# A four-layer network on one core: router softmax before the gates, four rank comparisons before the decay sums, inverse after the last comparison, and two stages reordered

**Trace summary.** How to read it: one execution, slowest core, us unless ns; L and a number is a source line. 1 busy time by engine, 2 the same in 40 slices (tenths; PEclk the granted TensorE clock), 3 DMA queues, 4 the chain that set the end, 5 groups by cost and what they waited for, 6 DMA issues and landing times. The chain is left out here.

```text
span 636.2 us, 10166 instructions
## 1 busy us (share of the span) xinstructions
PE 542.6 (85%) x3552; PEld 426.4 (67%) x3552; DVE 456.5 (72%) x797; ACT 393.3 (62%) x771; POOL 378.3 (59%) x296
## 2 busy tenths in 40 slices
PE   5999966587787878888798988898899998989997
PEld 2444565476575767566675856798688986776776
DVE  6799799999999998897273887443333576648662
ACT  4679799869979987455369774513211234747670
POOL 0578779989999996487550930474910671224530
PEclk9999679799899899999899998999999999999999
DMA  5035054345676650200070010430611210000002
GB/s 130 4 75 116 12 120 105 83 109 130 135 138 132 134 119 2 76 0 2 13 201 14 2 11 8 99 106 32 187 32 40 69 34 2 2 1 0 2 1 67
DMA packets 45820, 40.46 MB, mean 64 GB/s; under 512 B 12183, under 2 KB 32585, under 8 KB 45770
## 3 DMA queue, kind: packets, MB, share of 16 engines
q1 hardware_dynamic: 44746, 37.71, 25.1%
q0 software_dynamic: 1024, 2.10, 1.1%
HBM read 33.70 MB, written 6.09 MB: 63 GB/s over the span
## 5 line engine op out<-in xcount | busy, mean ns | idle before, releaser
L435 PE MATMUL bank<-all_ident,l0s_ring 128*128 128x128 f32 x512 | 71.9, 288 | 19.2 <-POOL l0s_ring L731 19.1
L435 PEld LDWEIGHTS bank<-all_ident,l0s_ring 128*128 128x128 f32 x512 | 60.8, 148 | 28.2 <-POOL l0s_ring L731 25.7
L860 DVE TENSOR_TENSOR_SCAN l0s_ring<-l_XM,l0s_ring,bank 128x512 f32<-128x512 f32 x62 | 74.7, 1255 | 1.8 <-PE bank L415 1.8
L731 POOL TENSOR_TENSOR l0s_ring<-l0s_ring,all_XF 128x1024 f32<-128x1024 f32 x31 | 66.3, 2158 | 8.7 <-issue 4.8
L415 PE MATMUL bank<-all_ident,all_XNT 128*128 128x128 f32 x312 | 50.5, 303 | 23.2 <-DVE l0s_ring L860 18.4
L731 POOL TENSOR_TENSOR l0s_ring<-l0s_ring,l0s_c_rest 128x1024 f32<-128x1024 f32 x32 | 65.4, 2066 | 6.2 <-DVE l0s_ring L860 3.5
L607 ACT ACTIVATE all_XNT<-l_wraw,l_wins 128x256 f32<-128x256 f32 x156 | 66.2, 498 | 0.5 <-PE bank L415 0.4
L860 DVE TENSOR_TENSOR_SCAN l0s_ring<-bank,l0s_ring 128x512 f32<-128x512 f32 x50 | 60.2, 1244 | 4.0 <-POOL l0s_ring L721 2.4
L415 PEld LDWEIGHTS bank<-all_ident,all_XNT 128*128 128x128 f32 x312 | 38.9, 155 | 30.6 <-issue 15.7
L586 ACT ACTIVATE l_XM<-l_DT,l_negA 128x512 f32<-128x512 f32 x78 | 50.8, 712 | 0.6 <-DVE l0s_ring L860 0.6
L721 POOL TENSOR_TENSOR l0s_ring<-l_DTU,l0s_b_all 128x1024 f32<-128x1024 f32 x20 | 40.2, 2009 | 0.0
(11 more groups left out here) (441 smaller groups left out, 1511.2 us busy)
## 6 DMA issues: line engine op xcount, KB each, us to landing
l0s_c_rest<-bc_rows SPq DMA_DIRECT2D x16, 512.0 KB, 5.4
all_XF<-bc_rows SPq DMA_DIRECT2D x16, 512.0 KB, 5.3
l0s_b_all<-bc_rows SPq DMA_DIRECT2D x20, 256.0 KB, 6.1
l_wall<-in_L_ffn_W SPq DMA_DIRECT2D x14, 256.0 KB, 4.7
all_X<-in_L_attn_x SPq DMA_DIRECT2D x4, 256.0 KB, 3.4
gx<-l1m_TD SPq DMA_DIRECT2D x1, 1024.0 KB, 5.2
gy<-l1m_TD SPq DMA_DIRECT2D x1, 1024.0 KB, 8.6
out<-all_X SPq DMA_DIRECT2D x4, 256.0 KB, 3.1
```

Source lines behind the costliest of these rows:

```text
L435: last = nc.tensor.matmul(y_of(k, j), hc[n % CRING][:, j, bass.ts(k, P)], S.ident[:, :], start=False, stop=(n % DS == DS - 1 and k % 2 == ...
L731: nc.gpsimd.tensor_tensor(hc[n % CRING][:, :, :], h(n)[:, :, :], wide(c_wide[p % HRING][:, n % 2, :]), ALU.mult).then_inc(hc_ready, 1)
L860: nc.vector.tensor_tensor_scan(h(n)[:, j, :], factor, added, before, ALU.mult, ALU.add).then_inc(h_ready, 1)
```

**Timings so far.**

| what | value |
| --- | --- |
| median of 3 runs | 640.13 us (639.52 to 640.41) |
| profiled execution, its time | 638.06 us |
| its span in the profile | 636.2 us |
| PE busy | 542.6 us, 85% |
| DVE busy | 456.5 us, 72% |
| ACT busy | 393.3 us, 62% |
| POOL busy | 378.3 us, 59% |
| layer 0's last stage ends | about 312 us |
| keys, gates, queries of layer 1 | about 319 to 339 us |
| triangle, comparisons, inverse | about 352 to 406 us |
| three levels of joining | 409.8 to 443 us |

**Computes.**

```python
def fp4_linear(x, w):                        # layer 0, feed-forward
    return einsum(fp4_quant_dequant(x), fp4_quant_dequant(w))
y0 = fp4_linear(silu(fp4_linear(x, w_gate)) * fp4_linear(x, w_up), w_down)

q, k, v = x @ Wq + bq, x @ Wk + bk, x @ Wv + bv          # layer 1, mixer
k = k / max(norm(k), 1e-12)
alpha, beta, gate = sigmoid(x @ Wa + ba), sigmoid(x @ Wb + bb), sigmoid(x @ Wg + bg)
S = S @ (alpha * (I - beta * k k^T)) + beta * v k^T      # per token, 256 steps
o = (q @ S) * gate
...
probs = softmax(tokens @ router_w.T)                     # layer 1, feed-forward
top1_idx, top1_prob = argmax(probs), max(probs)
order = lexsort((-top1_prob, top1_idx))                  # rank inside the expert
keep = rank < ceil(T / E * 1.25)                         # else expert 0
out = sum_e where(final_e == e, relu(tokens @ W1[e] + b1[e]) @ W2[e] + b2[e], 0)
```

**Change tried.** In layer 0's last stage PE turns a unit after the first of two gate and up projections instead of after both, ACT's silus are split in the same way, and the cast of the next layers' weights is six small instructions in units 1 to 6 instead of one in unit 2. In the first stage of layer 1 the weights are loaded in another order with a semaphore for each group, the layer norm goes by blocks of four tiles instead of eight, the router's exponential comes before the sigmoids (with a small exponential ahead of it), the probabilities are spread and copied between the gates, and the expert bias, the decay sums and the turned and spread probabilities use other banks. Three comparisons come before the reduction of the squared keys, a fourth behind the decay logarithms; the others follow the decay sums. The inverse comes in one piece behind the last comparison, with two additions of expert 0 (`vector_out`) around it. Three fillers of PE (`keep_clock`) are gone and one is shorter. The arithmetic is the same.

```diff
-    def scalar_cast(self, act):
+    def scalar_cast(self, act, n):
         act.wait_ge(self.loaded, 48 * len(self.layers))
-        self.nc.scalar.activation(self.wf[:, :, :, :, :], self.raw[:, :, :, :, :], ACT.Copy).then_inc(self.cast, 1)
+        self.nc.scalar.activation(self.wf[:, n // 3, n % 3, :, :], self.raw[:, n // 3, n % 3, :, :], ACT.Copy).then_inc(self.cast, 1)
 
     def tensor(self, pe, n):
-        pe.wait_ge(self.cast, 1)
+        pe.wait_ge(self.cast, n + 1)
...
-        def gate_up(u):
-            for t in range(u * UT, (u + 1) * UT):
+        def gate_up(u, ks=range(UT)):
+            for k in ks:
+                t = u * UT + k
...
                 down(u - 2)
             if u + 2 < NU:
-                gate_up(u + 2)
+                gate_up(u + 2, range(1))
             if 1 <= u <= NU:
                 turn(u - 1)
+            if u + 2 < NU:
+                gate_up(u + 2, range(1, UT))
             for n in W_AT.get(u, ()):
...
-                silus(v + 2)
+                silus(v + 2, range(1))
             if 1 <= v <= NU:
                 keep(v - 1)
-            if v == 2:
-                weights.scalar_cast(act)
+            if v + 2 < NU:
+                silus(v + 2, range(1, UT))
+            if 1 <= v <= len(FFN_LAYERS) * 3:
+                weights.scalar_cast(act, v - 1)
...
+    RANKS_FIRST = 4
...
-            def load(dst, src):
-                sp.dma_start(dst, src).then_inc(loaded, 16)
-            load(rw, W["L1_ffn_router_w"])
+            cols = (("k", 0, P), ("v", P, P), ("a", 2 * P, 1), ("b", 2 * P + 1, 1))
+            sp.dma_start(rw, W["L1_ffn_router_w"]).then_inc(rw_loaded, 16)
+            for n, c, width in cols:
+                sp.dma_start(wt[:, c:c + width], W["L1_attn_W" + n]).then_inc(wt_loaded, 16)
             sp.wait_ge(zeroed, 1)
-            c = 0
-            for n, width in (("k", P), ("v", P), ("a", 1), ("b", 1)):
-                load(wt[:, c:c + width], W["L1_attn_W" + n])
-                load(brow[0:1, c:c + width], row(W["L1_attn_b" + n]))
-                c += width
-            for i, n in enumerate("qg"):
-                load(wqg[:, i, :], W["L1_attn_W" + n])
-                load(bqg[:, i:i + 1], col(W["L1_attn_b" + n]))
+            for n, c, width in cols:
+                sp.dma_start(brow[0:1, c:c + width], row(W["L1_attn_b" + n])).then_inc(brow_loaded, 16)
+            for i, n in enumerate("gq"):
+                sp.dma_start(wqg[:, 1 - i, :], W["L1_attn_W" + n]).then_inc(qg_loaded, 16)
+                sp.dma_start(bqg[:, 1 - i:2 - i], col(W["L1_attn_b" + n])).then_inc(qg_loaded, 16)
...
-            keep_clock(nc, S, S.bank[5], 34)
-            pe.wait_ge(loaded, 16 * LOADS)
+            pe.wait_ge(rw_loaded, 16)
             nc.tensor.transpose(S.bank[7][:, 0:NE], rw, S.ident[0:NE, 0:NE]).then_inc(rw_turned, 1)
+            keep_clock(nc, S, S.bank[5], 26)
+            turn(0)
+            pe.wait_ge(brow_loaded, 64)
             nc.tensor.matmul(S.bank[6][:, 0:KVC], S.ones[0:1, :], brow[0:1, :], start=True, stop=True).then_inc(wide, 1)
-            turn(0)
+            pe.wait_ge(wt_loaded, 64)
+            pe.wait_ge(wt_ready, 1)
+            keys(0, 0, 2)
             turn(1)
-            pe.wait_ge(x_ready, NBLK)
-            pe.wait_ge(wt_ready, 1)
-            keys(0)
+            keys(0, 2, 4)
             turn(2)
             keys(1)
-            pe.wait_ge(E.zero_loaded, 80)
-            pe.wait_ge(bwide_ready, 1)
-            nc.tensor.transpose(bank_b[:, 0:NE * FE], brows, S.ident[0:NE * FE, 0:NE * FE]).then_inc(b_turned, 1)
             turn(3)
             keys(2)
-            pe.wait_ge(b_ready, 1)
+            pe.wait_ge(qg_loaded, 64)
+            pe.wait_ge(bwide_ready, 1)
             gates(0)
             keys(3)
-            for b in range(1, NBLK):
-                gates(b)
-            for b in range(NBLK):
+            pe.wait_ge(E.zero_loaded, 80)
+            nc.tensor.transpose(bank_b[:, 0:NE * FE], brows, S.ident[0:NE * FE, 0:NE * FE]).then_inc(b_turned, 1)
+            pe.wait_ge(b_ready, 1)
+            def queries(b):
                 pe.wait_ge(biased, CH - 3 + b)
                 nc.tensor.matmul(S.bank[b][:, :], wqg[:, 0, :], xcols(b), start=True, stop=True).then_inc(q_done, 1)
+
+            def spread_prob(b):
+                pe.wait_ge(probT_ready, 1)
+                if b >= 2:
+                    pe.wait_ge(prow_ready, b - 1)
+                for k in range(TPB):
+                    t = b * TPB + k
+                    last = nc.tensor.matmul(S.bank[4 + b % 2][:, bass.ts(k, P)], S.ident[:, t:t + 1].broadcast_to([P, P]), probT[:, :], start=True, stop=True)
+                last.then_inc(pr_done, 1)
+
+            def rank(j):
+                pe.wait_ge(ahead_ready, j + 1)
+                for i in range(CH):
+                    last = nc.tensor.matmul(bank_r[:, bass.ts(i, NE)], ahead[j % 2][:, bass.ts(i, P)], ohb[:, j, :],
+                                            start=(j == 0 and i == 0), stop=(j == CH - 1 and i == CH - 1))
+                last.then_inc(ranked, 1)
+
+            gates(1)
+            queries(0)
+            queries(1)
             pe.wait_ge(xf_ready, NBLK)
+            pe.wait_ge(prob_ready, 1)
+            nc.tensor.transpose(bank_pt[0:CH, 0:P], prob[:, :], S.ident[:, :]).then_inc(prob_turned, 1)
+            queries(2)
+            queries(3)
+            spread_prob(0)
+            spread_prob(1)
+            gates(2)
+            gates(3)
+            spread_prob(2)
+            spread_prob(3)
+            pe.wait_ge(prow_ready, NBLK)
             zero.tensor_up(pe, 0)
             zero.tensor_up(pe, 1)
             pe.wait_ge(gate_ready, NBLK)
-            pe.wait_ge(prob_ready, 1)
-            nc.tensor.transpose(bank_pt[0:CH, 0:P], prob[:, :], S.ident[:, :]).then_inc(prob_turned, 1)
+            pe.wait_ge(oh_ready, 1)
+            rank(0)
             zero.tensor_up(pe, 2)
-            pe.wait_ge(q_ready, NBLK)
-            pe.wait_ge(probT_ready, 1)
-            for b in range(NBLK):
-                for k in range(TPB):
-                    t = b * TPB + k
-                    last = nc.tensor.matmul(S.bank[b][:, bass.ts(k, P)], S.ident[:, t:t + 1].broadcast_to([P, P]), probT[:, :], start=True, stop=True)
-                last.then_inc(pr_done, 1)
+            rank(1)
             zero.tensor_up(pe, 3)
-            keep_clock(nc, S, bank_pt, 12)
             for t in range(2):
                 zero.tensor_out(pe, t)
+            rank(2)
             pe.wait_ge(made, 2)
+            pe.wait_ge(q_ready, NBLK)
             pe.wait_ge(la_ready, 1)
             nc.tensor.matmul(bank_g[:, 0:CH], upto[:, :], la, start=True, stop=True)
             nc.tensor.matmul(bank_g[:, CH:2 * CH], S.ones[:, :], la, start=True, stop=True).then_inc(g_done, 1)
             for t in range(2, TPB):
                 zero.tensor_out(pe, t)
-            pe.wait_ge(prow_ready, NBLK)
+            rank(3)
             pe.wait_ge(g_ready, 1)
             nc.tensor.transpose(bank_gt[0:CH, 0:P], g[:, :], S.ident[:, :]).then_inc(g_turned, 1)
             pe.wait_ge(gT_ready, 1)
             pe.wait_ge(e_ready, 2)
             pe.wait_ge(dif_ready, 1)
-            pe.wait_ge(oh_ready, 1)
             for j in range(CH):
                 if j < NBLK:
                     turn_rows(j)
                 if 1 <= j <= NBLK:
                     products(j - 1)
-                if j in (7, 10, 12, 13):
-                    pe.wait_ge(kt_ready, 2 * NBLK)
-                    keep_clock(nc, S, S.bank[0], 18 if j == 10 else 8)
-                pe.wait_ge(ahead_ready, j + 1)
-                for i in range(CH):
-                    last = nc.tensor.matmul(bank_r[:, bass.ts(i, NE)], ahead[j % 2][:, bass.ts(i, P)], ohb[:, j, :],
-                                            start=(j == 0 and i == 0), stop=(j == CH - 1 and i == CH - 1))
-                last.then_inc(ranked, 1)
+                if j < CH - RANKS_FIRST:
+                    rank(RANKS_FIRST + j)
...
-            for h in range(2):
-                act.wait_ge(moments_ready, h + 1)
-                nc.scalar.activation(sd[:, bass.ts(h, 8)], mv[:, bass.ts(h, 8), 1], ACT.Sqrt, bias=S.eps[:, 0:1]).then_inc(root_ready, 1)
-                act.wait_ge(shift_ready, h + 1)
-                normalise(2 * h)
-                if h:
-                    copy_x(1)
-                normalise(2 * h + 1)
-                if not h:
-                    copy_x(0)
+            for b in range(NBLK):
+                act.wait_ge(moments_ready, b + 1)
+                nc.scalar.activation(sd[:, quads(b)], mv[:, quads(b), 1], ACT.Sqrt, bias=S.eps[:, 0:1]).then_inc(root_ready, 1)
+                if b in (1, 3):
+                    copy_x(b // 2)
+                act.wait_ge(shift_ready, b + 1)
+                normalise(b)
             copy_x(2)
             copy_x(3)
-            act.wait_ge(loaded, 16 * LOADS)
-            for b in range(NBLK):
```

(115 more changed lines are left out.)

22 lines of the change are left out of this document (4 added, 18 removed).

**Outcome.** Change in run time: -0.43%.

The changed kernel takes 637.04 us (median of 19 runs, 633.78 to 643.62) against 639.58 us for the kernel before, measured along with it. The ratio is 0.9957 with a 95% interval of 0.9939 to 0.9976: it is faster, by 2.7 us going by the ratio (the medians are 2.5 us apart). One of the 19 runs, the one of 643.62 us, was in a slower state of the chip and is left out of the ratio. The profiled executions are 4.0 us apart, 632.2 us of span after 636.2. The other timed executions of the changed kernel spread over some 6 us, so one trace is not the median.

The account below looks back on a forecast made before the run. The prediction took the inverse to bound the kernel between 382.6 and 409.8 us. It summed 6.6 + 2 + 1 - 1.5 = 8.1 us of gain, so 632.0 us, between 627.5 and 636.5.

Parts of the forecast that it names:

- the inverse: Layer 1's inverse on VectorE: three comparisons and a wait for expert 0 leave it, taking 6.6 us off the path.
- layer 0: Layer 0's last stage, near GpSimd's pace with waits up to 1.51 us: turning earlier should give back 2 us.
- the norm and the loads: Start of layer 1: block-wise norm and earlier loads start the keys sooner; with ScalarE's queue still full, 1 us gained.
- a low clock of TensorE: At the joining: TensorE idles some 4 us without fillers and may begin at the low clock, 1.5 us against the gain.
- the early comparisons: Four comparisons ahead of the decay stage should find idle time on VectorE, idle some 5.5 us before the decay sums.
- The same time for the triangles: Triangles still have seven comparisons in front of them, as before, and end at the same time.
- The transfer hiding the last comparisons: The last five comparisons fill the diagonal blocks' way through DRAM, where VectorE did three and stood idle 2.5 us.
- The way back through DRAM: From the end of the inverse's last copy to the joining: the round trip of 12.2 us stays.
- The strongest way to the other side: Early comparisons delay squared-key reduction and decay sums by 5 us, the inverse's input is late, joining at low clock: 643 us.

Follow-up runs that it names:

- fillers in both places: The changed kernel with 12 TensorE fillers ahead of expert 0's first outputs and 34 ahead of the joining: 637.13 us, ratio 0.9961 to the kernel before.

**Why the prediction was wrong, and where it was right.**

The forecast was 632.0 us, with a range of 627.5 to 636.5: gains of 6.6 us (the inverse), 2 (layer 0) and 1 (the norm and the loads), less 1.5 for a low clock of TensorE. The kernel took 637.04 us and gained 2.7 us. Faster was right; the size was a third of the forecast. The main cause of the small gain is the new order of ScalarE's instructions ahead of the decay logarithms, which took back 5.2 of the 6.6 us that the inverse gave.

**The inverse in one piece: 6.6 us, right in these two traces.** This is the largest gain of the change. The inverse of the diagonal blocks on VectorE took 8.03 us instead of 14.65, a difference of 6.62, because the three comparisons and the wait for expert 0 no longer stood inside it. With the inverse put back into pieces in the changed kernel, it took 18.47 us, and the kernel 644.45 us: slower than the one before, at a ratio of 1.0070 (1.0042 to 1.0098). About 1 us of the 6.6 belonged to a low clock in the one trace that the forecast was read from: in the kernel with layer 0's part of the change alone, the same inverse with the same comparisons inside took 13.66 us, waited 0.98 us for expert 0 instead of 2.00, and had a granted clock of 1.00 from 390 to 394 us, where the kernel before had 0.68.

**The path up to the decay sums: the step that failed.** The prediction said that the block-wise norm and the earlier loads would bring 1 us up to the decay sums, although ScalarE's queue stays full, and that the early comparisons would find idle time. The keys did come 1.55 us earlier in their stage in the trace, but the kernel before had a granted clock of 0.57 from 314 to 318 us and the changed kernel 1.00. Among the kernels with the changed code, those with a low clock there took 19.94 to 21.91 us for that stretch, against 20.10 before and 18.55 in the changed kernel, so what the norm and the loads gave is not shown. From the last projected key to the subtraction that gives the decay logarithms it took 18.04 us instead of 12.80. This is no accident of one trace: five traces with ScalarE's new order have 18.04 or 18.05 us, and the two with the old order 12.80 and 12.81. From there to the decay sums it took 6.57 us instead of 5.67. Over the stage up to the decay sums that is 4.6 us lost where 1 us was to be gained, a miss of 5.6 us. It is as large as the whole 5.4 us by which the sum was too large; the other steps' errors cancel.

The order on ScalarE is what I had left out, and the early comparisons on VectorE add nothing to it: ScalarE ended the logarithm that the subtraction needs at 346.47 us, at the same time as VectorE the sums of squares behind its comparisons, 346.51, so that the subtraction would have stood there without them too (read from the trace; no run took them away alone). ScalarE's order was: the router's exponential ran first and the sigmoids with their table load only behind it, where before the load and the first sigmoid ran ahead of the last projected key; the engine stood idle 1.84 us for the turned probabilities; and the copies of the spread probabilities, 2.5 us, moved from behind the logarithms to ahead of them. With nothing changed but the squares of the keys, put into that idleness, and their sums, put ahead of the early comparisons, the subtraction came 2.1 us earlier after the last key, the joining 3.7 us earlier, and the kernel took 635.15 us, a ratio of 0.9928 (0.9902 to 0.9955); its interval overlaps that of the changed kernel's 0.9957 (0.9939 to 0.9976). Some 1.6 of the 3.7 us lie behind the subtraction, in a trace whose clock stayed at 1.00 at the first outputs of expert 0. The other 3.1 of the 5.2 us are read from the rows; no run took them away. I had read the 3.57 us that VectorE waited for the exponential as time that the probabilities would gain, without laying the same ScalarE instructions in their new order ahead of the logarithms.

**The low clock of TensorE: 1.5 us expected, right in one place, missed in another.** At the joining the first level took 5.47 us instead of 3.84, 1.6 us more, after 3.87 us of idleness, at a granted clock of 0.68 in that stretch. With 34 fillers (transposes whose result nobody reads) ahead of it, it took 3.84 us. What I missed is that a group of 12 fillers was also taken out ahead of expert 0's first outputs. TensorE stood idle 1.96 us there and then ran at a clock of 0.50, the level of 1.2 GHz; 16 matmuls took 3.78 us instead of 2.05. The Trainium skill, page "TensorE: Matmul & The Clock Gate", section "Part 1: The HAM clock gate", says that the array gets half its clock pulses when it has been idle and all of them when it has been busy; these rows agree.

With 12 fillers put back there, the decay sums came 2.2 us earlier after the logarithms, yet the kernel took 637.42 us, a ratio of 0.9961, and won nothing. The decay stage had started already, with GpSimd's scaling of the keys, and the inverse began 34.7 us after it with and without the fillers. The comparisons that started earlier ran beside GpSimd and were slower by 0.8 us in all, and the last two waited 1.4 us longer for TensorE, at a low clock in a new place. In the kernel with the squares and their sums early, the clock was 1.00 in both places, and the inverse began 33.25 us after GpSimd's scaling. So the loss from the clock ahead of the decay sums is real in the trace, and some 1.4 us of it seem to reach the inverse when no low clock follows; no timed run separates this from the rest.

**Layer 0: 2 us, right in the trace.** The stage took 48.07 us instead of 50.20 from its first product to its last rounding. Alone, this part gave 0.9983 (0.9963 to 1.0002), which is 1.1 us by the ratio and 2.0 us between the medians, and is told apart neither from 2 us nor from nothing.

**The same time for the triangles: nearly right. The transfer hiding the last comparisons: 1.9 us short.** From the decay sums to the start of the inverse it took 31.4 us instead of 30.7. Five comparisons had to fit behind the last triangle. The input of the inverse was fetched at about the same time as before (issued at 380.47 against 380.53 us), but the last comparison ended only at 384.55, so the inverse started at 384.48 instead of 382.59. The way back through DRAM, taken as 12.2 us from the end of the last copy, took 11.0, and gave 1.1 us back.

**The strongest way to the other side** in the forecast was that early comparisons hold up the decay sums by 5 us. The delay came, at nearly that size, by ScalarE's order instead, and the gains elsewhere were large enough to carry it. The low clock at the joining came with it. That the kernel came out faster all the same owes something to terms outside the trade of the inverse against ScalarE's order: from the last projected key to the second level of joining the changed kernel's trace takes 87.9 us, and the one before 87.2.

Balance of the two traces: -2.1 (layer 0) -1.6 (to the last key, clock included) +5.2 (to the logarithms) +0.9 (to the decay sums) +0.7 (to the inverse) -6.6 (inverse) -1.1 (way back) +1.6 (first level) +0.2 (rest) is -2.8 us with these roundings, close to the 2.7 us of the ratio. As the low clock fell differently in the two traces, that agreement is in part luck. What stays open is how often the low clock falls on the border of the layers. It was there in the kernel before (0.57 from 314 to 318 us) and in the traces of three of the kernels that share the changed kernel's code at that place, fillers at the outputs, fillers in both places and the inverse in pieces (0.57 to 0.76 between 306 and 310 us), it came later with the sums early (0.65 between 314 and 318 us), and it was not in the changed kernel's own trace. With fillers at the end of layer 0 the kernel took 636.72 us, a ratio of 0.9938 (0.9908 to 0.9968), which overlaps the changed kernel's.

**What to carry to other kernels.**

Taking foreign work out of the middle of a serial piece shortened the piece by that work's whole time here; what the kernel gains depends on the hole that the work goes to, so count the holes on every engine that it touches, not on the one that waited. When a step is moved to the front of an engine's queue, write out that queue in its new order up to the next result that something waits for: what is now ahead of that result is the price. A filler taken out, or one put back, can move the low clock of TensorE somewhere else; look where it falls before you count it as gained or lost, and look at the clock in both traces before you put a shorter stretch down to your edit.

**What the runs showed of the hardware that I had not expected.**

The same instructions ran at different clocks in different executions: the 16 turns at the start of layer 1 took 1.94 us in the changed kernel and 2.83 us in the kernel that differs from it only behind them, after a stretch at a granted clock of 0.57, and the last projected key came 3.1 us later. This may be one reason why timed executions of one kernel spread over some 6 us here; the timed executions have no traces that would show it.

VectorE's comparisons depend on what GpSimd does beside them: the same piece of 1,280 elements took 1.66 us beside GpSimd's multiplications of the keys, in the kernel with fillers ahead of expert 0's outputs, and 0.87 us in the changed kernel, where GpSimd was idle for nearly all of it; pieces of 128 elements took 1.13 us and 0.34 us. The Trainium skill, page "SBUF — State Buffer", section "Terms", says that the two engines arbitrate for one pair of ports, which one instruction holds while the other waits; the longer durations agree with that, though no run here took the keys' scaling away.
